# 32-head cross attention in 48-row halves: paired score products, three score banks, outputs copied by ScalarE

## The edit

Contraction tiles go from 96 rows to 48, and each item lives in rows 0 to 49 or 64 to 113 by its parity. Each query and key transfer becomes two, one for each half, and the zero rows go. In the steady loop one plain score product, one transposed product of another item in the other half, and a second plain product are issued together; the plain scores take turns in three banks; both value products come after all four of these groups; the turned maxima move to the free half of bank 6; the output copy goes from VectorE to ScalarE. Query tiles have six slots for three.

```diff
-    GROUPS, S_ROWS, T_ROWS, HD = 8, 96, 98, 8
+    GROUPS, S_ROWS, T_ROWS, HD = 8, 48, 50, 8
+    BASES = (0, 64)
...
+        for base in self.BASES:
+            sp.dma_start(self.kx[base + self.S_ROWS:base + self.T_ROWS, :, :],
+                         self.ones[0:2, :].unsqueeze(1).broadcast_to([2, self.GROUPS, TOK])).then_inc(self.sent.sem, 16)
...
+                    for base in self.BASES:
+                        sp.dma_start(self.kx[base + term:base + self.S_ROWS:TERMS, :, :], self.parts[:, part, :])\
+                            .then_inc(self.sent.sem, 16)
...
-            return n // GROUPS, n % GROUPS
-
-        def queries(rows, n, h, count=1):
-            return qx[rows, n // 4 % RINGS, 4 * (n % 4) + h:4 * (n % 4) + h + count, :]
+            return n // GROUPS, n % GROUPS // 4 * 4 + (0, 2, 1, 3)[n % 4]
+
+        def own_rows(n, first, last):
+
+            return slice(BASES[n % 2] + first, BASES[n % 2] + last)
+
+        def queries(n, first, last, h, count=1):
+            at = n % 4 // 2 * 4 + h
+            return qx[own_rows(n, first, last), n // 4 % SLOTS_Q, at:at + count, :]
+
+        def score_bank(n, u):
+
+            i = 4 * n + u
+            return i % 2 if n < LAG else (0, 1, 7)[(i - 4 * LAG) % 3]
...
-                            sp.dma_start(qx[term:TERMS * HD:TERMS, k % RINGS, :, :], parts[:, dt, part, seq_cols(b)])\
-                                .then_inc(part_in[k].sem, 16)
+                            for s, base in enumerate(BASES):
+                                sp.dma_start(qx[base + term:base + S_ROWS:TERMS, k % SLOTS_Q, :, :],
+                                             parts[64 * s:64 * s + 64, dt, part, seq_cols(b)])\
+                                    .then_inc(part_in[k].sem, 16)
...
+                def outputs(n):
+                    b, g = place(n)
+                    act.wait_ge(av_done.sem, av_done.at(n + 1))
+                    if b >= 2 and g == 0:
+                        act.wait_ge(dense_out.sem, dense_out.at(64 * (b - 1)))
+                    act.activation(av[:, b % 2, g, :], c.ps[:, 6, 0:SEQ], ACT.Copy).then_inc(out_done.sem, 1)
...
                 for n in range(N - 1):
                     exponentials(n + 1, 0)
+                    exponentials(n + 1, 1)
                     if n + TLAG < N:
                         max_rows(n + TLAG)
-                    exponentials(n + 1, 1)
+                    outputs(n)
+                outputs(N - 1)
...
+                def may_score(n, u):
+                    if u == 0 and n % 4 == 0:
+                        pe.wait_ge(part_in[n // 4].sem, part_in[n // 4].at(16 * 2 * TERMS))
+                    i = 4 * n + u
+                    if i == 4 * LAG + 2:
+                        pe.wait_ge(mt_done.sem, mt_done.at(TLAG))
+                    elif i > 4 * LAG + 2:
+                        pe.wait_ge(mx_done.sem, mx_done.at(i - 2))
+                    elif i > 1:
+                        pe.wait_ge(mx_done.sem, mx_done.at(i - 1))
...
+                def side_by_side(n, u, n_t, kt, h):
+
+                    may_score(n, u)
+                    if h == 0:
+                        may_score_t(n_t, kt)
+                    score(n, u, 0)
+                    mm = score_t(n_t, kt, h)
+                    if h:
+                        mm.then_inc(st_done.sem, 1)
+                    score(n, u, 1).then_inc(s_done.sem, 1)
...
                 for n in range(N - LAG):
-                    scores(n + LAG, 0)
-                    scores_t(n + 1, 0)
-                    scores(n + LAG, 1)
+                    side_by_side(n + LAG, 0, n + 1, 0, 0)
+                    side_by_side(n + LAG, 1, n + 1, 0, 2)
+                    side_by_side(n + LAG, 2, n + 1, 1, 0)
+                    side_by_side(n + LAG, 3, n + 1, 1, 2)
                     product(n, 0)
+                    product(n, 1)
                     max_transpose(n + TLAG)
-                    scores(n + LAG, 2)
-                    product(n, 1)
-                    scores(n + LAG, 3)
-                    scores_t(n + 1, 1)
                 for n in range(N - LAG, N):
                     scores_t(n + 1, 0)
                     product(n, 0)
-                    max_transpose(n + TLAG)
                     scores_t(n + 1, 1)
                     for s in LAST_SLOTS[n]:
                         turn_outputs(s)
                     product(n, 1)
+                    max_transpose(n + TLAG)
```

More of the change, by code:

```diff
@@ L1870, in _ @@
                         .then_inc(w_in, 16)
-                keys.clear(sp)
+                sp.wait_ge(keys.made.sem, 1)
                 alibi.moves(sp, keys)
@@ L2193, in open @@
         self.turnable = sb("ordered", [P, TT, CTX])
-        self.ones, self.zeros = sb("ones", [P, TOK], BF16), sb("zeros", [P, TOK], BF16)
+        self.ones = sb("ones", [P, TOK], BF16)
         self.full, self.rest, self.parts = sb("full", [CTX, TOK]), sb("rest", [CTX, TOK]), sb("parts", [CTX, 3, TOK], BF16)
@@ L2225, in constants @@
         pool.memset(self.ones[:, :], 1.0).then_inc(self.made.sem, 1)
[L2226 to L2233, removed]
     def remainder(self, pool):
@@ L2249, in send @@
                 if p == part:
[L2250 to L2253, removed]
+                    for base in self.BASES:
+                        sp.dma_start(self.kx[base + term:base + self.S_ROWS:TERMS, :, :], self.parts[:, part, :])\
+                            .then_inc(self.sent.sem, 16)
+        sp.wait_ge(self.sent.sem, 16 * 2 * (TERMS + 1))
 def cross_attention(c, keys):
@@ L2266, in cross_attention @@
     N = BATCH * GROUPS
-    S_ROWS, T_ROWS = keys.S_ROWS, keys.T_ROWS
-    UNITS = N // 4
+    S_ROWS, T_ROWS, BASES = keys.S_ROWS, keys.T_ROWS, keys.BASES
+    UNITS, SLOTS_Q = N // 4, 2 * RINGS
+    SHARE = HEADS // 4
     LAG, TLAG = 4, 3
@@ L2297, in cross_attention @@
         dense = sb("dense", [DENSE_ROWS, BATCH - 1, 4, SEQ])
-        qx = c.qflat[:, :].rearrange("p (r h q) -> p r h q", r=RINGS, h=HEADS // 2)
+        qx = c.qflat[:, :].rearrange("p (r h q) -> p r h q", r=SLOTS_Q, h=SHARE)
         kx = keys.kx
@@ L2318, in place, with max_bank @@
         def place(n):
-            return n // GROUPS, n % GROUPS
-        def queries(rows, n, h, count=1):
-            return qx[rows, n // 4 % RINGS, 4 * (n % 4) + h:4 * (n % 4) + h + count, :]
+            return n // GROUPS, n % GROUPS // 4 * 4 + (0, 2, 1, 3)[n % 4]
[7 more added lines that the diff above has]
+            return i % 2 if n < LAG else (0, 1, 7)[(i - 4 * LAG) % 3]
+        def max_bank(n):
+            return c.ps[0:MAXR, 7, 0:SEQ] if n < TLAG else c.ps[0:MAXR, 6, SEQ:2 * SEQ]
         def seq_cols(b):
@@ L2341, in head_inner @@
         def head_inner(t):
-            return c.xn[:, t, :].rearrange("p (a d h) -> p a h d", a=DT, d=HD)
+            return c.xn[:, t, :].rearrange("p (e d h) -> p e h d", d=HD, h=SHARE)
         def head_outer(t):
-            return c.x[:, t, :].rearrange("p (a h d) -> p a h d", a=DT, d=HD)
+            return c.x[:, t, :].rearrange("p (e h d) -> p e h d", d=HD, h=SHARE)
         def residual(s):
@@ L2370, in shift_rows @@
         def shift_rows(n):
-            return queries(slice(S_ROWS, T_ROWS), n, 0, 4)
+            return queries(n, S_ROWS, T_ROWS, 0, 4)
         with nc.Block() as block:
@@ L2417, in _ @@
                     if RINGS <= k < UNITS and step < 3:
-                        if step == 0:
-                            sp.wait_ge(st_done.sem, st_done.at(8 * (k - RINGS + 1)))
+                        if step == 0 and k >= SLOTS_Q:
+                            sp.wait_ge(st_done.sem, st_done.at(8 * (k - SLOTS_Q + 1)))
                         send(k, step, (hi_done, mid_done, lo_done)[step])
@@ L2500, in maxima @@
                         dve.tensor_reduce(nm[:, n % ITEMS, QT * u:QT * u + QT],
-                                          c.ps[:, u % 2, :].rearrange("p (t k) -> p t k", t=QT),
+                                          c.ps[:, score_bank(n, u), :].rearrange("p (t k) -> p t k", t=QT),
                                           AX.X, ALU.max, negate=True).then_inc(mx_done.sem, 1)
[L2504 to L2510, removed]
                 def quotients(s):
@@ L2545, in _ @@
                     maxima(n + LAG)
-                    outputs(n)
                 for n in range(N - LAG, N):
@@ L2575, in max_rows @@
                     act.wait_ge(tr_done.sem, tr_done.at(n + 1))
-                    act.activation(mT[:, n % ITEMS, :], c.ps[0:MAXR, 7, 0:SEQ], ACT.Copy).then_inc(mt_done.sem, 1)
+                    act.activation(mT[:, n % ITEMS, :], max_bank(n), ACT.Copy).then_inc(mt_done.sem, 1)
                     if n < TLAG:
@@ L2630, in turn, with score @@
                     mm.then_inc(xn_tr.sem, 1)
-                def scores(n, u):
[L2633 to L2644, removed]
+                def may_score(n, u):
[8 more added lines that the diff above has]
+                        pe.wait_ge(mx_done.sem, mx_done.at(i - 1))
```

(35 more changed lines are left out.)

## What the kernel has to compute

```python
def _L1_xattn_ref(q, k, v):        # QH, KVH = 32, 8; D = 8; G = 4
    qh = q.reshape(b, s, KVH, G, D).transpose(0, 2, 3, 1, 4)
    kh = k.reshape(b, s, KVH, D).transpose(0, 2, 1, 3)
    vh = v.reshape(b, s, KVH, D).transpose(0, 2, 1, 3)
    scale = 1.0 / jnp.sqrt(jnp.float32(D))
    scores = jnp.einsum('bkgsd,bktd->bkgst', qh, kh) * scale
    attn = jax.nn.softmax(scores, axis=-1) / DROPOUT
    out = jnp.einsum('bkgst,bktd->bkgsd', attn, vh)
    return out.transpose(0, 3, 1, 2, 4).reshape(b, s, E)
...
x = x + _L1_xattn_ref(_layernorm(x, axis=-1), ctx_512, ctx_512)
```

## The kernel as it stood

| | |
|---|---|
| median of three runs | 806.62 us (806.42 to 806.68) |
| profiled execution, its own time | 806.62 us |
| its span in the profile | 804.8 us |
| granted TensorE clock, mean | 0.949 |
| busy share of the span: TensorE, VectorE, ScalarE, GpSimd | 89%, 72%, 53%, 25% |

### Its profile

One profiled execution on the slowest core, in us unless ns is written; L12 is line 12 of the kernel. 1 busy time (PEld: TensorE's weight loads), 2 busy tenths in 40 slices (PEclk: granted clock), 3 DMA queues, 4 the chain that ended last, 5 costly groups with the idle time before them and its releaser, 6 DMA issues. The chain is left out here.

```text
span 804.8 us, 13314 instructions
## 1 busy us (share of the span) xinstructions
PE 716.4 (89%) x4826; PEld 464.7 (58%) x4826; DVE 577.6 (72%) x1117; ACT 425.7 (53%) x888; POOL 198.6 (25%) x298
## 2 busy tenths in 40 slices
PE   5999989999999999999746569999489999879997
PEld 3555666666676766666422435566344444468886
DVE  5578678686767768677489855575669999665665
ACT  4558754544636454462659555555356666533322
POOL 2423010303113030321317124220121111362450
PEclk9999999999999999999979679999859999969999
DMA  4725432120211112010052016220110323303111
GB/s 121 188 67 159 152 73 69 51 56 25 79 26 56 30 51 75 6 44 14 15 162 49 9 28 176 68 55 2 32 31 22 88 64 88 113 2 107 60 46 53
DMA packets 50272, 52.50 MB, mean 65 GB/s; under 512 B 10116, under 2 KB 40900, under 8 KB 50100
## 3 DMA queue, kind: packets, MB, share of 16 engines
q1 hardware_dynamic: 49574, 51.32, 23.3%
q10 hardware_dynamic: 634, 0.33, 0.2%
HBM read 26.84 MB, written 2.04 MB: 36 GB/s over the span
## 5 line engine op out<-in xcount | busy, mean ns | idle before, releaser
L427 DVE TENSOR_REDUCE a_nm<-ps 128x2 f32<-128x512 f32 (+1 forms) x112 | 75.3, 688 | 28.1 <-PE ps L723 19.4
L2500 DVE TENSOR_REDUCE x_nm<-ps 128x2 f32<-128x512 f32 x128 | 84.9, 686 | 12.4 <-PE ps L2641 10.1
L2585 ACT ACTIVATE x_pt<-ps 128x1024 f32<-128x1024 f32 x64 | 62.5, 1021 | 34.6 <-PE ps L2669 33.9
L1537 PE MATMUL ps<-m_xp,m_mp 128*128 128x512 f32 x288 | 75.4, 398 | 1.0 <-DVE m_wr L1227 1.0
L1408 ACT ACTIVATE m_junk<-ps,m_nm 128x256 bf16<-128x256 f32 x128 | 58.7, 485 | 22.7 <-DVE m_nm L1244 22.7
L1191 POOL TENSOR_SCALAR fw<-fw,finv 128x256 f32<-128x256 f32 x24 | 11.7, 486 | 216.3 <-PE ps L1615 216.3
L2641 PE MATMUL ps<-kx,a_qs 96*128 96x256 bf16 x256 | 53.1, 296 | 8.1 <-DMA a_qs<-a_ks 6.4
L1537 PEld LDWEIGHTS ps<-m_xp,m_mp 128*128 128x128 f32 x288 | 50.8, 188 | 14.7 <-issue 5.3
L3069 PE MATMUL ps<-x_xp,x_wp 128*128 128x512 f32 x216 | 55.2, 406 | 0.0
L1207 DVE TENSOR_TENSOR m_qcs<-ps,mw_tab 64x512 f32<-64x512 f32 x64 | 44.0, 688 | 7.3 <-PE ps L1537 4.2
L1214 DVE TENSOR_TENSOR m_qcs<-ps,mw_tab 128x512 f32<-128x512 f32 x64 | 41.1, 684 | 7.5 <-PE ps L1537 7.2
(11 more groups left out here) (306 smaller groups left out, 1687.3 us busy)
## 6 DMA issues: line engine op xcount, KB each, us to landing
a_qs<-a_parts SPq DMA_DIRECT2D x48, 128.0 KB
a_ks<-a_parts SPq DMA_DIRECT2D x48, 128.0 KB
m_q<-m_qs SPq DMA_DIRECT2D x32, 128.0 KB
x_gb<-scr_g SPq DMA_DIRECT2D x8, 512.0 KB, 3.6
fw<-in_f_w SPq DMA_DIRECT2D x12, 256.0 KB
a_qs<-a_ks SPq DMA_DIRECT2D x48, 64.0 KB
mw_wq<-in_m_wq SPq DMA_DIRECT2D x8, 256.0 KB, 2.9
mw_wo<-in_m_wo SPq DMA_DIRECT2D x8, 256.0 KB, 2.7
```

The lines of the kernel that those rows point to most:

```text
L427: dve.tensor_reduce(dst, src, AX.X, ALU.max, negate=True).then_inc(mx_done.sem, 1)
L1537: mm = pe.matmul(c.ps[:, QB_BANKS[k], :], mp[:, p % 2, w, dt, tile * P:(tile + 1) * P], xp[:, x, dt, half_cols(half)], start=((dt, w, x) = ...
L2500: dve.tensor_reduce(nm[:, n % ITEMS, QT * u:QT * u + QT], c.ps[:, u % 2, :].rearrange("p (t k) -> p t k", t=QT), AX.X, ALU.max, negate=Tru ...
L2585: act.activation(pt[:, n % 2, kt, :], c.ps[:, 2 + 2 * kt:4 + 2 * kt, :].rearrange("p b n -> p (b n)"), ACT.Exp, scale=SCALE).then_inc(exp_ ...
```

## Expected

It took VectorE and TensorE, both nearly full, to bound the steady items of the 32-head cross attention. Sum: 806.6 - 10.6 + 3.7 + 1 - 2 = 798.7 us; predicted 798.5 us, range 793 to 806.

## Timing with the edit

New time over old: 1.007, so slower.

The changed kernel takes 811.63 us (median of five runs, 810.48 to 812.48) against 806.62 us before; over all runs of both kernels the ratio is 1.007, 95% interval 1.0054 to 1.0085. It is slower, by 0.7%, and outside the predicted range of 793 to 806. One thing in the description of the kernel before has to be put right: all its queries fill 48 rows, and rows 48 to 95 only meet zero key rows.

The account below looks back on a forecast made before the run.

Parts of the forecast that it names:

- The two row halves stream together and an item takes 2.8 us: Steady cross-attention loop: 48-row scores and opposite-half transposed scores overlap, 1.7 us of columns becoming about 0.9; item 3.18 to 2.8 us.
- 28 items save 10.6 us, and a queue that is busy for 10.5 of 11.2 us in four items costs 1 us more: Steady loop: 28 x 0.38 = 10.6 us saved; 17 issues per four items may delay maximum rows, costing 1 us.
- The first scores come 3.7 us later, for six more issues: Start of the cross attention: each unit needs twelve query issues instead of six, 6 x 0.62 = 3.7 us later.
- The last four items give back 2 us, and the route through ScalarE takes some of it again: Stage end: products no longer wait for VectorE's output copy, perhaps 2 us back, some lost again to the ScalarE route.
- The strongest case for a slower kernel: Cross attention: halves do not stream together, about 2 us saved, start and queue cost 5 us, giving 809.5; slower chance 0.14.

## Afterwards

### Why the prediction was wrong

I had predicted 798.5 us, and it took 811.63. The main cause first. The change doubles the query transfers, from 48 issues to 96, and the queue that issues them also carries each item's maximum rows, which the transposed products of that item wait for. An issue takes about 0.66 us from start to start, with 64 KB before and with 32 KB after. The rows stood behind bursts of six, four and two query transfers, and TensorE ran dry for up to 2.6 us; after several of these gaps it ran at 1.2 GHz, where an item took 4.0 us without its gap (638.16 to 642.16) instead of 2.60. With the late query transfers left out, 28 items of the profiled execution took 76.45 us instead of 93.65, and with the weight loads moved out of the loop as well, 74.86 us. So of the 18.8 us lost there (93.65 less 74.86), 17.2 hang on the query transfers by these executions; the one without the late transfers was the fastest of its kernel, 2.6 us below the median, so that share may be smaller. By the medians the kernel took 795.58 and 793.01 us instead of 811.63. The same doubling put into the kernel before made it 811.78 us, as slow as the changed kernel, but its 28 items lost only 2.6 us; the changed kernel with half of the query transfers left out took 80.79 us for them, 5.9 more than 74.86. So the 18.8 us need both, the doubled transfers and the short items with little reserve.

- **The two row halves stream together and an item takes 2.8 us**: right in kind and too cautious. A score product and a transposed product of the other half start in the same hundredth of a microsecond, and an undisturbed item takes 2.60 us against 3.19 (609.81 less 606.62, where I had written 3.18). What sets it is ScalarE, which has no idle time there: 1.99 us of exponentials, then the row copy and the output copy at 0.28 and 0.31 us from start to start, where I had counted 0.36 and 0.4. VectorE does four maxima back to back in 2.49 us, where I had counted 2.72.
- **28 items save 10.6 us, and a queue that is busy for 10.5 of 11.2 us in four items costs 1 us more**: this is the step that failed. I had taken 0.62 us for an issue; at the measured 0.66 the 17 issues of four items are 11.2 us, and four items of 2.60 us last only 10.4. Two items in eight also send output rows. And the load comes in bursts: six query transfers take 4.0 us and more, while the rows could wait only a little. I never compared the burst with the reserve. From row copy to the product that needs it there were 2.49 us, of which 0.40 go to the issue and 1.88 from there to use, so 0.2 us for waiting in the queue, less than one query transfer. Before, of 4.51 us some 2.2 were left, enough for the burst of three, which took 2.00 us. Moving the value products and the turned maxima to the end of the item cost that reserve, which I had not looked at. The forecast for 28 items was 78.4 us (28 x 2.8) plus 1; they took 93.65.
- **The clock** was no term of my sum. From 604 to 680 us it averaged 0.86 against 1.00. It is a consequence of the gaps: with the late query transfers left out and the same products it was 1.00 again, although one gap of 1.37 us was left. I can split the 18.8 us only roughly: about 11 us are idle time of TensorE ahead of the scores that a transfer or "issue" ended; that the rest is mostly the lower clock is an estimate.
- **The first scores come 3.7 us later, for six more issues**: right. From the first query transfer to the first scores it took 9.26 us against 5.76, 3.5 more. With half the transfers left out it was 5.32 us.
- **The last four items give back 2 us, and the route through ScalarE takes some of it again**: right in kind. Their products start 2.9 to 3.3 us apart instead of 3.4 to 3.5, and from the first of them to the next stage it took 14.85 us against 16.02, so 1.2 us came back.
- **The strongest case for a slower kernel** was that the row halves do not stream together, that an item keeps some 3.1 us, and that the start and a queue that falls behind cost 5 us. Its 809.5 us came near by luck: it named the queue and the start, but its main condition did not hold, and the slower outcome did not need it.

My first explanation by experiment missed too. With the same 96 transfers, three behind each item's rows, I expected 792 us and measured 803.17: three query transfers and one of rows take 2.69 us of queue, more than the item. Order gives back 8.3 us of the items' time. The runs with fewer transfers gave back more (12.9 us with half of them, 17.2 without the late ones).

### What to carry to other kernels

When a change multiplies transfers, lay the issues of the queue against the new, shorter item, and the longest burst against the reserve of the smallest transfer that something waits for: here 4 us of burst stood against 2.5 us from copy to use, of which 0.2 were to spare. Reordering a loop to fill an engine can spend the reserve of a transfer that no busy share shows; read from the timeline when its data is ready and when it is needed, before and after. A faster inner loop makes the same queue load relatively larger, so its gain and its new bottleneck come together.

### What the runs showed of the hardware

- An issue on this queue costs the same for half the source rows and half the bytes: three query transfers of 64 KB took 2.00 us before, six of 32 KB 3.96 us after (613.70 to 617.66). With 32 KB written to four rows of the tile instead of eight, issues stood 0.59 us apart instead of 0.65.
- A row transfer of 4 KB takes 1.88 us from the start of its issue to the start of the product that waits for it (631.57 to 633.45 and 636.28 to 638.16), 2.62 us right behind the reading back of 288 KB of output rows, and 3.37 us when a load of 256 KB stood between.
- Two matmuls of 48 and 50 rows in different row halves, writing different banks, start together and cost no more than the longer one: two pairs start 0.23 us apart, with 512 columns each.
- Gaps of TensorE of 1.5 to 2.6 us were followed by the lower clock, though not each of them: behind one of 1.78 us, ended at 619.59 in the changed kernel, the value products at 621.09 still took 1.07 us, and so did those at 665.84 in the run with spread transfers, behind a gap of 2.03 us ended at 664.34. In that run a gap of 1.53 us, ended at 638.05, was followed by value products of 1.94 us at 639.56 instead of 1.07. The Trainium skill, "TensorE: Matmul & The Clock Gate", describes a clock that idleness lowers to 1.2 GHz and activity raises again; the trace agrees with the level, as the same products take 1.8 times as long.
